# Graph layer with a mixture of experts on one core: 2 KB runs in the transfers that transpose z, and a later place for z's scaling and edge addition

## The chip, the cores and the metric

One core of a Trainium2 chip runs the whole kernel. The time is device microseconds (us) of one execution. Before the change it is 1014.44 us, the median of three runs (1011.22 to 1016.08).

## The reference, cut to what matters

Node features `x` are 10000 rows of 512 numbers; 2500 edges join `src` to `dst`. Two layers are added to `x` one after the other:

```python
def gnn(x, edge_index, W, b):
    row = concat(edge_index[0], loops); col = concat(edge_index[1], loops)
    deg = segment_sum(ones, row)
    norm = deg[row] ** -0.5 * deg[col] ** -0.5
    return relu(segment_sum(norm[:, None] * (x @ W.T + b)[row], col))
def ffn(x):                     # 16 experts and 2 shared ones, 32 wide
    p = softmax(x @ gate_w.T)
    v, i = top_k(p, 4); v = softmax(v)
    combine = einsum('tk,tke->te', v, one_hot(i, 16))
    routed = sum(combine[:, e:e+1] * mlp(x, re_w1[e], re_b1[e], re_w2[e], re_b2[e]) for e in range(16))
    shared = sum(mlp(x, se_w1[j], se_b1[j], se_w2[j], se_b2[j]) for j in range(2)) / 2
    return routed + shared
x = x + gnn(layernorm(x), edge_index, L0_gnn_W, L0_gnn_b)
x = x + ffn(layernorm(x))       # mlp: gelu(x @ w1 + b1) @ w2 + b2
```

## The kernel before

The 10000 nodes are worked on in 20 groups of 500 (4 sub-tiles, j = 0 to 3, of 125 nodes on 125 partitions). A first part of about 160 us sorts out the edges, writes their sums to a table in DRAM (`edge_sums`) and splits the weights into a high and a low part; every product is made of three passes (high by high, low by high, high by low). Then comes the main loop, one **step** for each group. Groups 0 and 1 of the loop are written out, groups 2 to 17 are four rounds of a loop of four steps (each engine has its own loop and its own jump back), and groups 18 and 19 are written out again.

In its step for group g TensorE (`body` of the tensor block) runs: the first expert product (`ffn1`, L1340, 5 blocks of 12 matmuls), the turning of the gate's weights (`turn_comb`, L1379), then the graph product of group g + 1 (`gnn`, L1314, 4 sub-tiles of 12 matmuls) between the matmuls that spread the gate's weights over the hidden rows (`spread_comb`, L1391), then the second expert product (`ffn2`, L1358 and L1367, 4 sub-tiles) with the transposes of the next group's normalised rows between them. Instructions of an engine run in the order of its program; semaphores alone hold engines together.

The change is on the way of **z**, the normalised input of the graph product, of group g + 2. It takes this way in each of the steps 0 to 17:

- ScalarE scales x into `z_tile` (`scale1`, L637, four instructions), between the second and the third `gelu` of the step.
- VectorE adds the gathered edge sums to it (`add_edges`, L956, four), right behind the gate's last operation (`gate_combine`, L1072) and ahead of the operation on `h_hi` (L1122) that the first `spread_comb` waits for.
- VectorE then goes through residual, weighing and rounding work (L991, L996, L1008, L1013) and, behind `residual1(3)`, transposes z in blocks of 32 by 32 into `z_blocks` (`z_turn`, L971, four).
- SyncE issues 16 transfers from `z_blocks` back to `z_tile` that set the blocks in their places (`move_z`, L329, one for each pair a, q). It waits for all four transposes. Behind it on SyncE stand the store of this group's result (`store`, L320) and the load of a later group (`load`, L313).
- ScalarE rounds the moved columns to `zT_hi` (`z_high`, L660, four) as the last work of the step; it waits for all 16 transfers. Its next instruction is `logits_f` (L704), which TensorE needs in the next step.
- VectorE makes the low part `zT_lo` (`z_rest`, L977, four), also as the last work of its step; behind it stand `stats1` (L949, four) and the gate of the next step.

GpSimd (`rows_for`, L502 to L506) sets the gathers of the next edge sums going. It waits until the edge additions of the group before are done (semaphore `z_ready`), and stands behind its own small statistics (`ln2`, the last one at L538). ScalarE's `scale2` (L646), which makes the rows for the next expert product, waits for the same statistics.

The views that the transfers run between:

```python
z_blocks = sb("z_blocks", [128, D // 32, J, 32])
z_cols = z_tile[:, :, :].rearrange("p j d -> p (j d)").rearrange("p (c a j r) -> p c a j r", a=4, j=J, r=32)
```

Of the kernel before, what the change touches and what calls it, by code (L numbers as in the profile page):

```python
# [45 lines left out]
def gnn_moe(nc, x, src, dst, gnn_w, gnn_b, gate_w, re_w1, re_b1, re_w2, re_b2, se_w1, se_b1, se_w2, se_b2, out):  # L46
    N, D = x.shape
# [4 lines left out]
    KC = D // 128  # L52
    J = 4
# [23 lines left out]
    with ctx:  # L77
        def sb(name, shape, dt=F32, scope=ctx):
            return scope.enter_context(nc.sbuf_tensor(name, shape, dt))
# [96 lines left out]
        u_tile = sb("u_tile", [128, J, D])  # L176
        z_tile = sb("z_tile", [128, J, D])
        zT_hi, zT_lo = sb("zT_hi", [128, J, KC, 128], F32R), sb("zT_lo", [128, J, KC, 128], F32R)
        z_blocks = sb("z_blocks", [128, D // 32, J, 32])
        z_cols = z_tile[:, :, :].rearrange("p j d -> p (j d)").rearrange("p (c a j r) -> p c a j r", a=4, j=J, r=32)  # L180
        xn_tile = sb("xn_tile", [128, J, D])
        xT_hi, xT_lo = sb("xT_hi", [128, KC, J, P], F32R), sb("xT_lo", [128, KC, J, P], F32R)
        hid = sb("hid", [128, MC + 1, GN])
# [106 lines left out]
        def _(sp):  # L290
# [32 lines left out]
            def move_z(k, u):  # L323

                g, _, _ = steps(k, u)
                sp.wait_ge(z_blocked, J * (g - 1))
                for a in range(4):
                    for q in range(4):
                        sp.dma_start(z_cols[32 * q:32 * (q + 1), :, a, :, :].rearrange("p c j r -> p c (j r)"),  # L329
                                     z_blocks[32 * a:32 * (a + 1), :, :, :].rearrange("p (c q) j r -> p c q (j r)", q=4)[:, :, q, :]  # L330
                                     ).then_inc(z_moved, 16)

            def first():
# [233 lines left out]
        def _(act):  # L567
            sc = nc.scalar
# [86 lines left out]
            def z_high(k, u, c):  # L655
                g, _, _ = steps(k, u)
                if c == 0:
                    act.wait_ge(z_moved, 256 * (g - 1))
                    act.wait_ge(gnn_done, J * g)
                sc.activation(zT_hi[:, :, c, :].rearrange("p j (a r) -> p a j r", r=32), z_cols[:, c, :, :, :],  # L660
                              ACT.Copy).then_inc(zT_hi_ok, 1)

            def xn_hi(k, u, j):
# [36 lines left out]
            def body(k, u, more=2):  # L700
                g, _, _ = steps(k, u)
                act.wait_ge(ffn1_done, 5 * g + 1)
                after(act, lg_turned, g)
                sc.activation(logits_f[:, :], ps[:, BANK[0], 0:GN], ACT.Copy).then_inc(act_done, 1)  # L704
                after(act, h_lo_ok, 6 * (g - 1) + 1)
                sc.activation(hid[SH0:128, MC, :], ps[SH0:128, BANK[0], 0:GN], ACT.Gelu,
                              bias=b1[SH0:128, MC:MC + 1]).then_inc(act_done, 1)
                act.wait_ge(act_done, 6 * g + 2)
                sc.activation(h_lo[SH0:128, MC, :], hid[SH0:128, MC, :], ACT.Copy)
                sc.activation(h_hi[SH0:128, MC, :], hid[SH0:128, MC, :], ACT.Copy).then_inc(h_hi_ok, 1)  # L710
                gelu(k, u, 0)
                tanh(k, u, 0)
                gelu(k, u, 1)
                tanh(k, u, 1)
                if more == 2:
                    scale1(k, u + 2)
                gelu(k, u, 2)
                gelu(k, u, 3)
                act.wait_ge(comb_turned, g + 1)
                sc.activation(h_hi[0:CW, MC, :], ps[0:CW, SMALL, 0:GN], ACT.Copy).then_inc(h_hi_ok, 1)  # L720
                h_high(k, u, 0)
                h_high(k, u, 1)
                h_high(k, u, 2)
                h_high(k, u, 3)
                if more:
                    scale2(k, u + 1)
                    for j in range(J):
                        xn_hi(k, u + 1, j)
                if more == 2:
                    for c in range(KC):  # L730
                        z_high(k, u + 2, c)
# [5 lines left out]
        def _(dve):  # L737
            v = nc.vector
# [226 lines left out]
            def z_turn(k, u):  # L965

                g, _, _ = steps(k, u)
                after(dve, z_moved, 256 * (g - 2))
                for j in range(J):
                    dve.wait_ge(z_ready, J * g + j + 1)  # L970
                    v.transpose(z_blocks[:, :, j, :], z_tile[:, j, :].rearrange("p (b f) -> p b f", f=32)).then_inc(z_blocked, 1)  # L971

            def z_rest(k, u, c):
                g, _, _ = steps(k, u)
                dve.wait_ge(zT_hi_ok, J * g + c + 1)
                hi = f32(zT_hi[:, :, c, :]).rearrange("p j (a r) -> p a j r", r=32)
                v.tensor_tensor(zT_lo[:, :, c, :].rearrange("p j (a r) -> p a j r", r=32), z_cols[:, c, :, :, :], hi,  # L977
                                ALU.subtract).then_inc(zT_lo_ok, 1)

            def xn_low(k, u, j):  # L980
# [129 lines left out]
            def body(k, u, more=2):  # L1110
                g, _, _ = steps(k, u)
                if more == 2:
                    stats1(k, u + 2)
                gate_probs(k, u)
                dve.wait_ge(h_hi_ok, 6 * g + 1)
                v.tensor_tensor(h_lo[0:SF, MC, :], hid[SH0:128, MC, :], f32(h_hi[SH0:128, MC, :]),
                                ALU.subtract).then_inc(h_lo_ok, 1)
                gate_combine(k, u)
                if more == 2:
                    add_edges(k, u + 2)  # L1120
                dve.wait_ge(h_hi_ok, 6 * g + 2)
                v.tensor_tensor(h_hi[LOW:CW, MC, :], ps[LOW:CW, SMALL, 0:GN], f32(h_hi[LOW:CW, MC, :]),  # L1122
                                ALU.subtract).then_inc(h_lo_ok, 1)
                if more and u:
                    residual1(k, u + 1, 0)
                weigh(k, u, 0)
                weigh(k, u, 1)
                if more and u:
                    residual1(k, u + 1, 1)
                h_low(k, u, 0)  # L1130
                h_low(k, u, 1)
                weigh(k, u, 2)
                weigh(k, u, 3)
                if more:
                    residual1(k, u + 1, 2)
                h_low(k, u, 2)
                h_low(k, u, 3)
                if more:
                    residual1(k, u + 1, 3)
                if more == 2:  # L1140
                    z_turn(k, u + 2)
                residual2(k, u, 0)
                residual2(k, u, 1)
                if more:
                    xn_low(k, u + 1, 0)
                    xn_low(k, u + 1, 1)
                residual2(k, u, 2)
                if more:
                    xn_low(k, u + 1, 2)
                    xn_low(k, u + 1, 3)  # L1150
                residual2(k, u, 3)
                if more == 2:
                    for c in range(KC):
                        z_rest(k, u + 2, c)
# [318 lines left out]
```

## Time and profile before

| what | value |
|---|---|
| median of three runs | 1014.44 us (1011.22 to 1016.08) |
| the profiled execution | 1011.85 us, its span 1010.1 us |
| TensorE matmul | busy 924.8 us, 92% of the span |
| TensorE weight load | busy 745.9 us, 74% |
| VectorE | busy 715.2 us, 71% |
| ScalarE | busy 415.1 us, 41% |
| GpSimd | busy 365.7 us, 36% |
| DMA | 80.53 MB in 88742 packets |

The median is of whole executions; all other numbers are of the one profiled execution. It took 1011.85 us, 1.75 us more than its span, and lies 2.6 us under the median. A matmul is counted as busy until its result is through the pipeline, so consecutive ones overlap and a busy TensorE is not TensorE at its peak. In the rows PE is TensorE's matmul, PEld its weight load, DVE VectorE, ACT ScalarE, POOL GpSimd, SPq the issuing of transfers by SyncE.

### The profile page before, as it was taken

How to read it: one execution, taken by the hardware profiler on the slowest of the kernel's cores; microseconds unless marked ns; L12 is line 12 of the kernel's file. 1: busy time of each engine (PE TensorE's matmuls, PEld its weight loads, DVE VectorE, ACT ScalarE, POOL GpSimd, SP SyncE). 2: the span in 40 equal slices, each digit the busy share in tenths (PEclk: the TensorE clock that was granted, in tenths of full speed). 3: DMA queues.
4: the chain of work that ended last, by engine and by line, in shares of the span. 5: the costliest groups of instructions: out<-in, count | busy, mean ns of one | idle time of the engine just before them, and what ended most of it. 6: DMA issues, size and time to landing. Idle time of an engine off the chain costs nothing.

```text
span 1010.1 us, 14000 instructions
## 1 busy us (share of the span) xinstructions
PE 924.8 (92%) x4224; PEld 745.9 (74%) x4224; DVE 715.2 (71%) x1603; ACT 415.1 (41%) x697; POOL 365.7 (36%) x705
## 2 busy tenths in 40 slices
PE   6458388999999999899999989999998999999997
PEld 6347266788787787688878778877876788788885
DVE  6767766776967769477686857769676686876644
ACT  3363225444353443435254343433434254352431
POOL 8887745314243142423414233241432414231010
PEclk9577778999999999899999999999999999999999
DMA  6755240133151331504224041331514224132111
GB/s 162 183 145 131 61 113 10 34 100 91 42 133 35 98 91 41 134 11 121 51 82 122 21 125 31 101 91 42 132 28 106 46 86 113 30 82 43 41 42 41
DMA packets 88742, 80.53 MB, mean 80 GB/s; under 512 B 39475, under 2 KB 76339, under 8 KB 83664
## 3 DMA queue, kind: packets, MB, share of 16 engines
q1 hardware_dynamic: 62904, 70.12, 27.2%
q0 software_dynamic: 25760, 9.42, 4.4%
q8 instruction: 42, 0.69, 0.3%
q14 instruction: 36, 0.29, 0.1%
HBM read 55.06 MB, written 25.60 MB: 80 GB/s over the span
## 4 chain that ended last, share of the span: by engine, by line
PE 61%; DVE 15%; POOL 8%; issue 6%; SPq 6%; DMA 3%; ACT 1%; DVEq 0%; POOLq 0%
PE ps L1340 20%; PE ps L1314 17%; PE ps L1367 15%; SPq L329 6%; PE ps L1358 2%; PE ps L1295 2%; DMA z_tile<-z_blocks 2%; POOL x_tile L423 2%; PE ps L1391 2%; DVE h_lo L1013 2%; DVE z_blocks L971 1%; DVE zT_lo L977 1%; DVE x_tile L991 1%; DVE st L949 1%; POOL sums L452 1%
## 5 line engine op out<-in xcount | busy, mean ns | idle before, releaser
L484 POOL TENSOR_TENSOR sc<-st 125x4 f32<-125x4 f32 x40 | 10.6, 265 | 510.7 <-DVE st L996 353.3
L1367 PE MATMUL ps<-w_hi,h_hi 128*125 128x512 f32 x320 | 126.3, 395 | 1.1 <-DVE h_lo L1013 1.1
L1340 PE MATMUL ps<-xT_hi,w_hi 128*128 128x500 f32 x400 | 116.0, 405 | 12.2 <-issue 10.5
L1367 PE MATMUL ps<-w_lo,h_hi 128*125 128x512 f32 x320 | 126.1, 394 | 0.0
L1367 PE MATMUL ps<-w_hi,h_lo 128*125 128x512 f32 x320 | 125.8, 393 | 0.0
L1002 DVE TENSOR_TENSOR x_tile<-ps,x_tile 125x512 f32<-125x512 f32 x80 | 54.6, 682 | 99.4 <-PE ps L1367 99.4
L510 POOL DMA_INDIRECT u_tile<-edge_sums,row_idx x80 | 103.2, 1290 | 36.1 <-issue 36.1
L646 ACT ACTIVATE xn_tile<-x_tile,sc 125x512 f32<-125x512 f32 x80 | 58.7, 805 | 137.6 <-POOL sc L538 137.6
L1340 PE MATMUL ps<-xT_hi,w_lo 128*128 128x500 f32 x400 | 109.7, 397 | 0.0
L1340 PE MATMUL ps<-xT_lo,w_hi 128*128 128x500 f32 x400 | 108.0, 392 | 0.0
L678 ACT ACTIVATE h_hi<-hid 128x500 fp32r<-128x500 f32 x80 | 48.3, 624 | 127.7 <-DVE hid L1008 127.7
L1340 PEld LDWEIGHTS ps<-xT_hi,w_hi 128*128 128x128 f32 x400 | 75.4, 194 | 29.6 <-issue 12.2
L1314 PE MATMUL ps<-wg_hi,zT_hi 128*125 128x512 f32 x320 | 91.3, 408 | 1.3 <-DVE x_tile L991 1.3
L1314 PE MATMUL ps<-wg_hi,zT_lo 128*125 128x512 f32 x320 | 90.2, 405 | 0.0
L1340 PEld LDWEIGHTS ps<-xT_hi,w_lo 128*128 128x128 f32 x400 | 77.4, 194 | 16.6
L1314 PE MATMUL ps<-wg_lo,zT_hi 128*125 128x512 f32 x320 | 88.9, 400 | 0.0
L1340 PEld LDWEIGHTS ps<-xT_lo,w_hi 128*128 128x128 f32 x400 | 76.0, 190 | 15.9
L991 DVE SCALAR_TENSOR_TENSOR x_tile<-ps,x_tile 125x512 f32<-125x512 f32 x80 | 54.9, 686 | 33.5 <-PE ps L1314 32.8
L983 DVE TENSOR_TENSOR xT_lo<-ps,xT_hi 128x500 fp32r<-128x500 f32 x80 | 50.6, 674 | 36.7 <-ACT xT_hi L666 34.2
L660 ACT ACTIVATE zT_hi<-z_tile 128x512 fp32r<-128x512 f32 x72 | 39.5, 620 | 87.6 <-DMA z_tile<-z_blocks 87.6
L977 DVE TENSOR_TENSOR zT_lo<-z_tile,zT_hi 128x512 fp32r<-128x512 f32 x72 | 45.0, 686 | 40.4 <-ACT zT_hi L660 40.4
L1314 PEld LDWEIGHTS ps<-wg_hi,zT_lo 128*125 128x125 f32 x320 | 60.6, 189 | 16.4
(208 smaller groups left out, 1809.4 us busy)
## 6 DMA issues: line engine op xcount, KB each, us to landing
z_tile<-z_blocks SPq DMA_DIRECT2D x288, 64.0 KB
x_tile<-in_x SPq DMA_DIRECT2D x20, 896.0 KB
out<-x_tile SPq DMA_DIRECT2D x19, 896.0 KB
edge_sums<-sums SPq DMA_DIRECT2D x4, 672.0 KB
x_tile<-in_x SPq DMA_DIRECT2D x20, 104.0 KB
out<-x_tile SPq DMA_DIRECT2D x19, 104.0 KB
edge_sums<-sums SPq DMA_DIRECT2D x4, 448.0 KB
u_tile<-edge_sums,row_idx POOLq DMA_INDIRECT x80
```

Of the source, the lines that this page charges most:

```text
L329: sp.dma_start(z_cols[32 * q:32 * (q + 1), :, a, :, :].rearrange("p c j r -> p c (j r)"), z_blocks[32 * a:32 * (a + 1), :, :, :].rearrange ...
L510: gp.indirect_dma_start(u_tile[0:P, j, :], None, table, bass.IndirectOffsetOnAxis(row_idx[0:P, j:j + 1], 0), bounds_check=table_end, oob_i ...
L646: sc.activation(xn_tile[0:P, j, :], x_tile[slot][0:P, j, :], ACT.Identity, bias=sc2[0:P, 11, j:j + 1], scale=sc2[0:P, 9, j:j + 1]).then_in ...
L660: sc.activation(zT_hi[:, :, c, :].rearrange("p j (a r) -> p a j r", r=32), z_cols[:, c, :, :, :], ACT.Copy).then_inc(zT_hi_ok, 1)
L678: sc.activation(h_hi[:, m, :], hid[:, m, :], ACT.Copy).then_inc(h_hi_ok, 1)
L977: v.tensor_tensor(zT_lo[:, :, c, :].rearrange("p j (a r) -> p a j r", r=32), z_cols[:, c, :, :, :], hi, ALU.subtract).then_inc(zT_lo_ok, 1)
L983: v.tensor_tensor(xT_lo[:, :, j, :], ps[:, TR[j % 2], 0:KC * P].rearrange("p (c q) -> p c q", q=P), f32(xT_hi[:, :, j, :]), ALU.subtract). ...
L991: v.scalar_tensor_tensor(out=x_j, in0=ps[0:P, BANK[5 + j], :], scalar=0.0, in1=x_j, op0=ALU.max, op1=ALU.add).then_inc(x1_done, 1)
L1002: v.tensor_tensor(x_j, ps[0:P, BANK[9 + j], :], x_j, ALU.add).then_inc(out_ready, 1)
L1314: op = t.matmul(ps[0:P, BANK[5 + j], :], lhs[:, j, c, 0:P], rhs[:, c, :], start=n == 0, stop=n == 3 * KC - 1)
L1340: op = t.matmul(ps[:, BANK[pos], 0:GN], lhs[:, c, m, :], rhs[:, c, :, :].rearrange("p j q -> p (j q)"), start=n == 0, stop=n == 3 * KC - 1)
L1367: op = t.matmul(ps[0:P, BANK[9 + j], :], lhs[:, m, j * P:(j + 1) * P], rhs[:, m, :], start=False, stop=m == MC - 1 and n == 2)
```

## The change

In `z_blocks` and in the moved form of `z_tile` the index that tells transfers apart (q or a) is put outside the index c of the 128-column block. What one transfer moves on a partition was four runs of 128 numbers (512 bytes), and is now one run of 512 numbers (2048 bytes). `z_turn`, `z_high` and `z_rest` read and write the same numbers through the new views. `scale1` stands behind the last `h_high`, ahead of `scale2`; `add_edges` stands behind `residual1(3)`; `z_turn` stands behind `residual2(0)` instead of ahead of it.

```diff
-        z_blocks = sb("z_blocks", [128, D // 32, J, 32])
-        z_cols = z_tile[:, :, :].rearrange("p j d -> p (j d)").rearrange("p (c a j r) -> p c a j r", a=4, j=J, r=32)
+        z_blocks = sb("z_blocks", [128, 4, KC, J, 32])
+        z_cols = z_tile[:, :, :].rearrange("p j d -> p (j d)").rearrange("p (a c j r) -> p a c j r", a=4, j=J, r=32)
...
-                        sp.dma_start(z_cols[32 * q:32 * (q + 1), :, a, :, :].rearrange("p c j r -> p c (j r)"),
-                                     z_blocks[32 * a:32 * (a + 1), :, :, :].rearrange("p (c q) j r -> p c q (j r)", q=4)[:, :, q, :]
+                        sp.dma_start(z_cols[32 * q:32 * (q + 1), a, :, :, :].rearrange("p c j r -> p (c j r)"),
+                                     z_blocks[32 * a:32 * (a + 1), q, :, :, :].rearrange("p c j r -> p (c j r)")
                                      ).then_inc(z_moved, 16)
...
                 tanh(k, u, 1)
-                if more == 2:
-                    scale1(k, u + 2)
                 gelu(k, u, 2)
...
                 h_high(k, u, 3)
+                if more == 2:
+                    scale1(k, u + 2)
                 if more:
                     scale2(k, u + 1)
...
-                    v.transpose(z_blocks[:, :, j, :], z_tile[:, j, :].rearrange("p (b f) -> p b f", f=32)).then_inc(z_blocked, 1)
+                    v.transpose(z_blocks[:, :, :, j, :].rearrange("p q c r -> p c q r"),
+                                z_tile[:, j, :].rearrange("p (c q f) -> p c q f", q=4, f=32)).then_inc(z_blocked, 1)
...
                 gate_combine(k, u)
-                if more == 2:
-                    add_edges(k, u + 2)
                 dve.wait_ge(h_hi_ok, 6 * g + 2)
...
                 if more:
                     residual1(k, u + 1, 3)
                 if more == 2:
+                    add_edges(k, u + 2)
+                residual2(k, u, 0)
+                if more == 2:
                     z_turn(k, u + 2)
-                residual2(k, u, 0)
                 residual2(k, u, 1)
```

On VectorE, in a step of the written-out part, this stands from the gate's last operation to the second sub-tile of the graph residual before the change (`comb` is the gate's result, `hid` the hidden rows of the experts):

```order
L1072 TENSOR_TENSOR comb<-gt,gs 125x4x48
L956 SCALAR_TENSOR_TENSOR z_tile<-u_tile,sc,z_tile 125x512 x4
L1122 TENSOR_TENSOR h_hi<-ps,h_hi 16x500
L991 SCALAR_TENSOR_TENSOR x_tile<-ps,x_tile 125x512
L996 BN_STATS st<-x_tile 125x6
L1008 TENSOR_TENSOR hid<-ps,hid 128x500 x2
L991 SCALAR_TENSOR_TENSOR x_tile<-ps,x_tile 125x512
```

and this with it (a line number is one less or one more because lines were moved):

```order
L1073 TENSOR_TENSOR comb<-gt,gs 125x4x48
L1121 TENSOR_TENSOR h_hi<-ps,h_hi 16x500
L992 SCALAR_TENSOR_TENSOR x_tile<-ps,x_tile 125x512
L997 BN_STATS st<-x_tile 125x6
L1009 TENSOR_TENSOR hid<-ps,hid 128x500 x2
```

The four edge additions are gone from between the gate and the operation on `h_hi`. Further down the same step, around the transposes, before:

```order
L1013 TENSOR_TENSOR h_lo<-hid,h_hi 128x500 x2
L991 SCALAR_TENSOR_TENSOR x_tile<-ps,x_tile 125x512
L996 BN_STATS st<-x_tile 125x6
L971 STREAM_TRANSPOSE z_blocks<-z_tile 128x16x32 x4
L1002 TENSOR_TENSOR x_tile<-ps,x_tile 125x512 x2
L983 TENSOR_TENSOR xT_lo<-ps,xT_hi 128x4x125 x2
```

and with the change:

```order
L1014 TENSOR_TENSOR h_lo<-hid,h_hi 128x500 x2
L992 SCALAR_TENSOR_TENSOR x_tile<-ps,x_tile 125x512
L997 BN_STATS st<-x_tile 125x6
L956 SCALAR_TENSOR_TENSOR z_tile<-u_tile,sc,z_tile 125x512 x4
L1003 TENSOR_TENSOR x_tile<-ps,x_tile 125x512
L971 STREAM_TRANSPOSE z_blocks<-z_tile 128x4x4x32 x4
L1003 TENSOR_TENSOR x_tile<-ps,x_tile 125x512
L984 TENSOR_TENSOR xT_lo<-ps,xT_hi 128x4x125 x2
```

Four edge additions and one residual addition now stand ahead of the transposes. On SyncE, one step of the loop, before:

```order
L329 DMA z_tile<-z_blocks 32x4x128 x16
L320 ISA
L320 DMA out<-x_tile 112x2048
L320 ISA
L320 DMA out<-x_tile 13x2048
```

and with the change:

```order
L329 DMA z_tile<-z_blocks 32x512 x16
L320 ISA
L320 DMA out<-x_tile 112x2048
L320 ISA
L320 DMA out<-x_tile 13x2048
```

The number of transfers and their place among the others stay, and each loses one dimension on both its sides.

## Rows read from the trace of the kernel before

**Rows 1.** The page: busy time by engine, and DMA packets.

```profile
PE 924.8 (92%) x4224; PEld 745.9 (74%) x4224; DVE 715.2 (71%) x1603; ACT 415.1 (41%) x697; POOL 365.7 (36%) x705
...
DMA packets 88742, 80.53 MB, mean 80 GB/s; under 512 B 39475, under 2 KB 76339, under 8 KB 83664
```

**Rows 2.** Windows by engine: one undisturbed step (from L1340 to L1340).

```profile
core 0: us, PE busy (x) PEld busy (x) DVE busy (x) ACT busy (x) POOL busy (x), PEclk, DMA share, GB/s
...
932.69:974.23 41.54, 41.54 (x194) 33.75 (x192) 24.22 (x59) 15.52 (x27) 3.02 (x12) 1.00 0.10 29
```

**Rows 3.** Windows by engine: steps 1 to 4, 7 and 8, 11, 12, 15 to 18.

```profile
204.06:372.20 168.14, 167.61 (x769) 134.35 (x768) 125.84 (x284) 72.74 (x124) 54.67 (x124) 1.00 0.33 80
...
461.76:545.43 83.67, 83.53 (x386) 67.28 (x384) 62.91 (x142) 36.41 (x62) 28.68 (x63) 1.00 0.32 80
...
633.90:675.55 41.65, 41.65 (x193) 33.59 (x192) 31.45 (x71) 18.24 (x31) 13.70 (x31) 1.00 0.31 77
675.55:718.20 42.65, 42.24 (x193) 33.51 (x192) 31.46 (x71) 18.14 (x31) 13.70 (x31) 1.00 0.33 81
...
807.91:974.23 166.32, 166.32 (x770) 134.85 (x768) 118.57 (x272) 70.23 (x120) 36.88 (x98) 1.00 0.24 60
```

**Rows 4.** Windows, first L1340 to first L1358: an undisturbed step, steps 5, 9, 13.

```profile
891.14:917.83 26.69, 26.69 (x122) 21.76 (x120) 22.94 (x58) 13.29 (x23) 5.80 (x14) 1.00 0.16 46
372.20:399.26 27.06, 27.06 (x122) 21.61 (x121) 22.94 (x58) 13.20 (x23) 3.44 (x12) 1.00 0.29 82
545.43:572.82 27.39, 27.23 (x121) 21.52 (x120) 22.94 (x58) 13.19 (x23) 3.45 (x12) 1.00 0.28 81
718.20:745.72 27.52, 27.35 (x122) 21.52 (x121) 22.95 (x58) 13.19 (x23) 3.45 (x12) 1.00 0.28 81
```

**Rows 5.** TensorE's waits for nothing shown, and a window behind one.

```profile
PE ps L1340 <- issue: 10.5, 3, 4.2
...
417.55:422.00 4.45, 4.45 (x11) 3.60 (x12) 2.50 (x4) 2.19 (x4) 0.00 (x0) 0.50 0.72 233
```

**Rows 6.** Timeline of VectorE in step 8 (start, duration, instruction, idle before).

```profile
517.53 2.73 DVE L956 SCALAR_TENSOR_TENSOR z_tile<-u_tile,sc,z_tile 125x512 f32<-125x512 f32 x4
520.38 0.67 DVE L1122 TENSOR_TENSOR h_hi<-ps,h_hi 16x500 fp32r<-16x500 f32 x1
...
532.19 2.47 DVE L971 STREAM_TRANSPOSE z_blocks<-z_tile 128x512 f32<-128x512 f32 x4
534.59 0.65 DVE L1002 TENSOR_TENSOR x_tile<-ps,x_tile 125x512 f32<-125x512 f32 x1
...
539.47 1.26 DVE L983 TENSOR_TENSOR xT_lo<-ps,xT_hi 128x500 fp32r<-128x500 f32 x2 [1.48 <-ACT xT_hi L666]
...
548.77 2.50 DVE L977 TENSOR_TENSOR zT_lo<-z_tile,zT_hi 128x512 fp32r<-128x512 f32 x4 [2.45 <-ACT zT_hi L660]
```

**Rows 7.** Timeline of SyncE, ScalarE, GpSimd and TensorE around it.

```profile
534.70 10.28 SPq L329 DMA_DIRECT2D z_tile<-z_blocks  x16
...
527.90 1.21 ACT L678 ACTIVATE h_hi<-hid 128x500 fp32r<-128x500 f32 x2 [3.42 <-DVE hid L1008]
536.03 2.94 ACT L646 ACTIVATE xn_tile<-x_tile,sc 125x512 f32<-125x512 f32 x4 [6.91 <-POOL sc L538]
...
548.11 2.19 ACT L660 ACTIVATE zT_hi<-z_tile 128x512 fp32r<-128x512 f32 x4 [5.06 <-DMA z_tile<-z_blocks]
...
535.93 0.18 POOL L502 COPY row_idx<-table_row 125x4 uint32 x1
...
559.88 0.65 PE L1379 MATMUL ps<-ident,comb 125*128 125x125 f32 x4 [0.17 <-DVE comb L1072]
```

**Rows 8.** Timeline of ScalarE: first use of z in steps 7, 11 and 12.

```profile
462.75 2.20 ACT L660 ACTIVATE zT_hi<-z_tile 128x512 fp32r<-128x512 f32 x4 [3.40 <-DMA z_tile<-z_blocks]
...
635.94 2.20 ACT L660 ACTIVATE zT_hi<-z_tile 128x512 fp32r<-128x512 f32 x4 [4.46 <-DMA z_tile<-z_blocks]
...
678.68 2.20 ACT L660 ACTIVATE zT_hi<-z_tile 128x512 fp32r<-128x512 f32 x4 [5.51 <-DMA z_tile<-z_blocks]
```

**Rows 9.** SyncE's transfers by line: issue time in ns (min/median/max), first and last start.

```profile
L329 SPq DMA_DIRECT2D z_tile<-z_blocks x288: 592/601/1860, 193.3 to 932.3; - x144
...
L377 SPq DMA_DIRECT2D out<-x_tile x8: 316/360/404, 998.1 to 1007.7; - x8
...
L351 SPq DMA_DIRECT2D w_n<-in_L_ffn_se_w x2: 517/557/597, 127.3 to 127.9; - x2
...
L307 SPq DMA_DIRECT2D edge_sums<-sums x16: 304/442/1243, 53.8 to 112.2; - x16
```

More of the change, by code:

```diff
@@ L659, in z_high @@
                     act.wait_ge(gnn_done, J * g)
-                sc.activation(zT_hi[:, :, c, :].rearrange("p j (a r) -> p a j r", r=32), z_cols[:, c, :, :, :],
+                sc.activation(zT_hi[:, :, c, :].rearrange("p j (a r) -> p a j r", r=32), z_cols[:, :, c, :, :],
                               ACT.Copy).then_inc(zT_hi_ok, 1)
@@ L976, in z_rest @@
                 hi = f32(zT_hi[:, :, c, :]).rearrange("p j (a r) -> p a j r", r=32)
-                v.tensor_tensor(zT_lo[:, :, c, :].rearrange("p j (a r) -> p a j r", r=32), z_cols[:, c, :, :, :], hi,
+                v.tensor_tensor(zT_lo[:, :, c, :].rearrange("p j (a r) -> p a j r", r=32), z_cols[:, :, c, :, :], hi,
                                 ALU.subtract).then_inc(zT_lo_ok, 1)
```

## The prediction

> **What bounds the kernel now.** I read the page first, then windows of single steps, then the timeline around z, then SyncE's transfers by line. The page shows a TensorE that is nearly always busy [rows 1], so a step is as long as TensorE's own work unless something holds it. An undisturbed step is 41.54 us with TensorE busy throughout and its granted clock full [rows 2]. All that can be won by moving other engines' work is what the steps take beyond that. Twelve steps without a loop's jump take 168.14, 83.67, 41.65, 42.65 and 166.32 us [rows 3]; less 4, 2, 1, 1 and 4 times 41.54 they are 1.98, 0.59, 0.11, 1.11 and 0.16 over, 3.95 us together. The six steps next to the three jumps back (5 and 6, 9 and 10, 13 and 14) are over by 18.5 us in all, but most of this is another thing: TensorE waits 10.5 us in three waits for nothing that the profile shows, and then works at half of its full clock, 1.2 instead of 2.4 GHz, for about 4.5 us each time [rows 5]. What is of the same kind as in the other steps shows in the part from the first expert product to the start of the second: 26.69 us undisturbed, 27.06, 27.39 and 27.52 in steps 5, 9 and 13 [rows 4], 1.9 us over together. So **5.9 us** in all are lost to something within the steps.
>
> What it is: in step 8 the four transposes of z end at 534.66, SyncE issues its 16 transfers in 10.28 us, and ScalarE, which had been idle 5.06 us for them, begins on z at 548.11 [rows 6, 7]. The next step had begun at 545.43 (the boundary of the windows); I call the difference, 2.68 us, the **arrival** of z. ScalarE's logits and VectorE's low part (548.77), statistics and gate all stand behind it in their queues, and TensorE finds the gate's result late at 559.88 [rows 6, 7]. The arrival was 0.99 us in step 7, 2.04 in step 11 and 3.13 in step 12 [rows 8]; step 11 lost 0.11 us and step 12 lost 1.11 [rows 3]. So up to about 2.0 us an arrival is free, and beyond it each us costs one. The 15 arrivals at steps without a jump ahead of them lie from 0.99 to 3.13, mean 2.20; put into this rule they give 5.4 us, near the 5.9 measured.
>
> **The change, part by part.** *Edge additions and scaling moved.* The four additions (2.73 us) leave the stretch between the gate and the operation on `h_hi`, which began right behind them at 520.38 [rows 6] and is what the first spreading matmul needs. About 0.3 us of a late step's loss lies there. The additions now stand ahead of the transposes, and so does one residual addition of 0.65 us. The transposes begin 2.73 + 0.65 = 3.38 us later, at 535.57 instead of 532.19 in step 8. The scaling costs VectorE no wait: ScalarE's last `h_high` is over at 529.11 and it then sat idle 6.91 us until 536.03 [rows 7]; four scalings of together 2.93 us (as the same four on xn took 2.94) fit in, ending at 532.05, each ahead of its addition.
>
> What else is queued behind the moved work: the second residual addition now follows the transposes at about 538.1 instead of 537.3, done at 538.8; the next operation there waited for ScalarE until 539.47 anyway [rows 6], so 0.7 us of cover are left. GpSimd's next gathers wait for the edge additions, which now end at 534.92; its row copy ran at 535.93 behind its statistics [rows 7], so 1.0 us is left. Both are costed at nothing; if the cover is gone, each us goes to the next group's transposes (xT) or to the gathers, which have most of a step to land. The store is next on SyncE, and waits for the last residual addition after the step's end, so earlier or equal issues cost it nothing. Transposes and roundings handle the same number of elements in the same blocks: nothing, with no reason for a gain.
>
> *Transfers with 2 KB runs.* The 16 issues are spaced by 0.601 us each [rows 9] plus 0.04 between them (10.28 / 16 = 0.643). The trace of before shows no transfer from SBUF to SBUF with one run on each side. Nearest rows: transfers out of SBUF, 304 ns at the least for sums with three dimensions on one side, 360 ns for result rows of 2 KB, also two-dimensional; and 557 ns for 64 rows of 2 KB that come in behind a larger transfer [rows 9]. The bounds are 304 and 601 ns (nothing gained). I take **350 ns**, near the result rows, since these have the form and the run length that z gets, and left SBUF as z does. Then 16 issues take 16 x 0.39 = 6.2 us, 4.1 less than now, and the arrival of z is 3.38 - 4.1 = 0.7 us earlier. The time from the last issue to ScalarE's start was 548.11 - 544.98 = 3.1 us here [rows 7]; I leave it as it is. Of the 88742 packets 76339 are under 2 KB and 39475 under 512 B [rows 1], and the difference, 36864, is just 288 transfers of 128 runs; this becomes 9216. That could shorten the tail, which I keep as a reserve.
>
> The Trainium skill (DMA: Bandwidth & Descriptors, section Why small descriptors are slow (HBM only)) says that transfers between two SBUF places do not suffer from short runs. By that rule the fewer runs buy nothing in moving the bytes; no row here can show it yet, and it makes a rival below.
>
> *Sum.* With arrivals 0.7 us earlier, 15 arrivals lie between 0.3 and 2.4; the rule leaves 0.4 to 0.6 us of loss, and the part behind the gate is gone besides. 5.9 - 0.5 = 5.4 us are won: 1011.85 - 5.4 = 1006.4 against the profiled execution. That execution lies 2.6 us under the median; the same difference from the median gives 1014.44 - 5.4 = **1009.0 us**. More than 5.9 us can come only from the jumps (their 16.6 us are TensorE's idle time and slow clock, at which fewer packets might nibble; I take 3 us either way at most). This case's own range is 1003 to 1013.
>
> **The rivals.** *The issue does not get shorter.* If SyncE's 0.60 us belongs to a transfer with SBUF on both sides and not to its three dimensions, only the later place is left. For it: transfers with three dimensions on their DRAM side were issued in 304 ns [rows 9], so a third dimension by itself cost them nothing. Against it: in those the SBUF side is one run, while z's has three dimensions on both sides. The arrival is then 3.38 us later: 15 x (2.20 + 3.38 - 2.0) = 53.7 us of loss instead of 5.9, some 4.5 us more in the three steps behind a jump, and 0.3 us a step less behind the gate (-4.5): +48, **1062 us**. It decides from an issue of 0.39 us on: 16 x (0.39 + 0.04) = 6.9 = 10.28 - 3.38. Should waits of 3 us cost the clock as the jumps do, up to 35 us more. This rival is the side where the kernel gets slower. The rule of the Trainium skill (DMA: Bandwidth & Descriptors) named above would end here too, its chance being the 0.27 of this case.
>
> *A shortening that is too small.* At about 0.42 us an issue (between the 360 and the 557 ns rows) 16 take 7.4 us and z arrives 0.5 us later: 15 x (2.20 + 0.5 - 2.0) = 10.5, 11.5 with the two early ones left at none, less 5.9, less about 3 behind the gate: +2 to +6, **1018 us**.
>
> *The transfers do not bound it.* If what counts is the tail, in which the gathers share the DMA engines, faster issues only pile up there: arrivals as now, a loss as now less the 3 us behind the gate: 1011 to 1015, **1014 us**. For it: the tail is already 3.1 us. Against it: the transfers move 64 KB each 0.64 us with DMA time to spare (mean share 0.32 in these steps [rows 3]).
>
> **How the numbers follow.** Shorter issues as costed: 0.52. No shortening: 0.27. Too small a shortening: 0.12. Bound by the tail: 0.09. What a measurement of this kernel can tell from no change is about 0.5%, 5.1 us. The first case lies just at that border: of its 0.52 I give 0.31 to faster, 0.20 to the same and 0.01 to slower. Too small a shortening gives 0.01, 0.06 and 0.05; the tail 0.01, 0.08 and 0. No shortening is slower throughout. Together faster 0.33, same 0.34, slower 0.33. The time is that of the likeliest case, 1009.0 us. To leave out no more than 2 in 10 the range must reach from 1003 into the case without shortening, to its sum with 3 us for the uncertain part: **1003 to 1065**; outside are the slow clock and longer waits.
>
> **What would show it.** Right: L329 at about 350 ns each, 16 of them in 6 to 6.5 us; transposes starting 3.4 us later against the step; ScalarE's start on z at 0.3 to 2.4 us behind each step's start; steps without a jump at 41.5 to 41.7 us, no wait of L1379 for `comb`; ScalarE's idle time ahead of L646 cut from 6.9 to about 4 us; TensorE's waits at the jumps unchanged. Wrong: L329 at 0.6 us and TensorE waiting for logits or the gate by some 3 us in each step; or 350 ns issues with a tail of 4 us or more; or new waits of xT's low part (L984) or of the gathers.

## The result and the profile after

The changed kernel takes 1047.87 us (median of 4 runs, 1047.05 to 1049.25) beside 1015.18 us for the kernel before on the same chip: ratio 1.0328, 95% interval 1.0307 to 1.0349. It is 33 us slower, where 5 us faster was forecast as the likeliest. The profiled execution took 1049.25 us, its span is 1047.5 us, 37.4 us more than that of before.

The page after: busy time by engine, and packets (compare [rows 1]).

```profile
PE 925.0 (88%) x4224; PEld 737.9 (70%) x4224; DVE 713.6 (68%) x1603; ACT 415.9 (40%) x697; POOL 396.3 (38%) x705
...
DMA packets 61094, 80.53 MB, mean 77 GB/s; under 512 B 39475, under 2 KB 39475, under 8 KB 56016
```

TensorE's matmuls, VectorE and ScalarE do the same work in the same time. GpSimd alone is busy for longer, 396.3 us instead of 365.7, with the same 705 instructions: 30.6 us more. The 36864 packets of 512 bytes became 9216 of 2 KB.

Windows after: step 17, which no jump and no late z touches, and its part from the first L1359 on (`ffn2`); compare [rows 2, 4].

```profile
926.40:969.67 43.27, 41.83 (x193) 33.59 (x192) 31.35 (x71) 18.25 (x31) 10.63 (x26) 1.00 0.19 50
953.07:969.67 16.60, 15.16 (x73) 11.91 (x72) 11.07 (x18) 6.27 (x10) 4.77 (x12) 1.00 0.21 49
```

The same part of step 17 before, from the bounds in [rows 2, 4]:

```profile
917.83:932.69 14.86, 14.86 (x73) 11.99 (x72) 8.52 (x14) 4.95 (x8) 3.02 (x12) 1.00 0.33 63
```

So a step that should be 41.5 us is 43.27, and all of it is in `ffn2`: 16.60 instead of 14.86, with TensorE idle for 1.44 of it. What it waits for is in its waits after:

```profile
PE ps L1296 <- ACT xn_tile L646: 25.1, 18, 1.5
...
PE ps L1341 <- issue: 10.7, 3, 4.3
...
PE ps L1380 <- DVE comb L1073: 4.7, 12, 2.0
...
PE ps L1341 <- ACT logits_f L704: 2.2, 5, 0.6
```

The first wait is new, and comes in all 18 steps that have edge additions: the transposes of the next normalised rows (`turn_xn`) wait for ScalarE's `scale2`. The waits at the jumps are as before [rows 5]. ScalarE in turn waits for GpSimd, as the timeline of step 8 shows (compare [rows 6, 7]). VectorE after:

```profile
548.16 2.72 DVE L956 SCALAR_TENSOR_TENSOR z_tile<-u_tile,sc,z_tile 125x512 f32<-125x512 f32 x4
550.80 0.68 DVE L1003 TENSOR_TENSOR x_tile<-ps,x_tile 125x512 f32<-125x512 f32 x1
551.40 2.48 DVE L971 STREAM_TRANSPOSE z_blocks<-z_tile 128x512 f32<-128x512 f32 x4
```

GpSimd after:

```profile
548.39 0.57 POOL L484 TENSOR_TENSOR sc<-st 125x4 f32<-125x4 f32 x1 [16.46 <-DVE st L997]
548.92 0.70 POOL L485 TENSOR_TENSOR sc<-st 125x4 f32<-125x4 f32 x1
549.58 0.70 POOL L486 TENSOR_TENSOR sc<-st 125x4 f32<-125x4 f32 x1
550.36 0.58 POOL L488 TENSOR_TENSOR sc<-sc 125x4 f32<-125x4 f32 x1
550.89 0.19 POOL L489 TENSOR_TENSOR sc<-sc,inv 125x4 f32<-125x4 f32 x1
...
553.51 0.20 POOL L538 TENSOR_TENSOR sc<-zero,sc 125x4 f32<-125x4 f32 x1
```

The same chain before:

```profile
532.42 0.20 POOL L484 TENSOR_TENSOR sc<-st 125x4 f32<-125x4 f32 x1 [16.71 <-DVE st L996]
532.58 0.21 POOL L485 TENSOR_TENSOR sc<-st 125x4 f32<-125x4 f32 x1
532.73 0.21 POOL L486 TENSOR_TENSOR sc<-st 125x4 f32<-125x4 f32 x1
533.01 0.20 POOL L488 TENSOR_TENSOR sc<-sc 125x4 f32<-125x4 f32 x1
...
535.79 0.20 POOL L538 TENSOR_TENSOR sc<-zero,sc 125x4 f32<-125x4 f32 x1
```

While VectorE makes its four additions (548.16 to 550.88), each of GpSimd's four small operations takes about as long as one addition; the first one behind them is at 0.19 us again. Start to start they stand 0.53, 0.66 and 0.78 us apart instead of 0.16, 0.15 and 0.28, so this isn't a matter of how a duration is recorded. The chain from the start of L484 to the end of L538 is 5.32 us instead of 3.57, **1.75 us more**. Beside transposes and beside additions that read one operand from PSUM (L1003) GpSimd is not held up.

ScalarE and SyncE after:

```profile
553.74 2.93 ACT L646 ACTIVATE xn_tile<-x_tile,sc 125x512 f32<-125x512 f32 x4 [5.84 <-POOL sc L538]
...
566.18 2.20 ACT L660 ACTIVATE zT_hi<-z_tile 128x512 fp32r<-128x512 f32 x4 [5.42 <-DMA z_tile<-z_blocks]
...
553.91 10.04 SPq L329 DMA_DIRECT2D z_tile<-z_blocks  x16
```

SyncE's transfers by line after (compare [rows 9]):

```profile
L329 SPq DMA_DIRECT2D z_tile<-z_blocks x288: 512/591/1817, 196.8 to 970.5; - x144
```

The issue of a transfer went from 601 to 591 ns, so 16 take 10.04 us instead of 10.28. The arrival of z in step 9 is 566.18 - 563.17 = 3.01 us, where 563.17 is that step's first L1341.

Summed over the steps 1 to 18, read from the first matmul of each part (17 of these steps have the edge additions, step 18 has none): `ffn2` 308.6 us instead of 278.3 (+30.3), the part up to `comb` 268.8 instead of 261.9 (+6.9), the part between 228.1 instead of 230.0 (-1.9). With step 0 (+3.2) and what is ahead of it (-1.1) that is the whole difference of the spans.

### The profile page after: what moved, and what is told of

Read it like the earlier page. It is cut to its first block, busy times and chain, and to the rows that moved or that the text cites. A ratio compares the mean times of both kernels' runs of the same rounds, so it can differ in the third digit from the quotient of the medians.

```text
span 1047.5 us, 14000 instructions
## 1 busy us (share of the span) xinstructions
PE 925.0 (88%) x4224; PEld 737.9 (70%) x4224; DVE 713.6 (68%) x1603; ACT 415.9 (40%) x697; POOL 396.3 (38%) x705
## 4 chain that ended last, share of the span: by engine, by line
PE 33%; DVE 31%; SPq 12%; issue 9%; POOL 8%; DMA 4%; ACT 2%; DVEq 1%; POOLq 0%; ACTq 0%
SPq L329 12%; PE ps L1315 11%; PE ps L1341 10%; PE ps L1368 5%; DVE h_lo L1014 4%; DVE z_tile L956 4%; DVE x_tile L992 3%; DMA z_tile<-z_blocks 3%; DVE z_blocks L971 3%; DVE zT_lo L978 3%; DVE st L949 2%; DVE hid L1009 2%; POOL x_tile L423 2%; DVE st L997 2%; PE ps L1237 1%
## 5 line engine op out<-in xcount | busy, mean ns | idle before, releaser
L484 POOL TENSOR_TENSOR sc<-st 125x4 f32<-125x4 f32 x40 | 17.2, 429 | 518.3 <-DVE st L997 347.5
L1341 PE MATMUL ps<-xT_hi,w_hi 128*128 128x500 f32 x400 | 115.6, 403 | 14.7 <-issue 10.7
L1341 PE MATMUL ps<-xT_hi,w_lo 128*128 128x500 f32 x400 | 109.2, 395 | 0.0
L1341 PE MATMUL ps<-xT_lo,w_hi 128*128 128x500 f32 x400 | 107.8, 391 | 0.0
L1341 PEld LDWEIGHTS ps<-xT_hi,w_hi 128*128 128x128 f32 x400 | 74.6, 191 | 34.6 <-issue 12.9
L1003 DVE TENSOR_TENSOR x_tile<-ps,x_tile 125x512 f32<-125x512 f32 x80 | 54.4, 680 | 62.6 <-PE ps L1368 62.6
L1341 PEld LDWEIGHTS ps<-xT_hi,w_lo 128*128 128x128 f32 x400 | 76.8, 192 | 16.3
L1341 PEld LDWEIGHTS ps<-xT_lo,w_hi 128*128 128x128 f32 x400 | 76.0, 190 | 16.1
L673 ACT ACTIVATE hid<-ps,b 128x500 f32<-128x500 f32 x80 | 54.1, 677 | 47.2 <-PE ps L1341 46.7
```

Source lines behind the costliest of these rows:

```text
L673: sc.activation(hid[:, m, :], ps[:, BANK[1 + m], 0:GN], ACT.Gelu, bias=b1[:, m:m + 1]).then_inc(act_done, 1)
L1003: v.tensor_tensor(x_j, ps[0:P, BANK[9 + j], :], x_j, ALU.add).then_inc(out_ready, 1)
L1341: op = t.matmul(ps[:, BANK[pos], 0:GN], lhs[:, c, m, :], rhs[:, c, :, :].rearrange("p j q -> p (j q)"), start=n == 0, stop=n == 3 * KC - 1)
```

## The experiments

Theory A: the loss is GpSimd's. VectorE's edge additions read both operands from SBUF; beside them GpSimd's small operations are held up, its second statistics end 1.75 us later, and `scale2` and `turn_xn` with them; the layout is near neutral because the issue price stayed. The rivals are a costly layout (B), ScalarE's scalings in front of `scale2` (C), and VectorE's own queue being longer (D).

**Layout alone.** The kernel before with the new views of `z_blocks` and `z_tile`, in the transfers, the transposes and the roundings too, and nothing moved.

```diff
-        z_blocks = sb("z_blocks", [128, D // 32, J, 32])
+        z_blocks = sb("z_blocks", [128, 4, KC, J, 32])
...
-"p (c a j r) -> p c a j r"
+"p (a c j r) -> p a c j r"
```

> The kernel before with the new layout of z_blocks and z_cols alone, nothing moved. Theory A (the loss of the change comes from the additions now running beside GpSimd's second statistics, whose small operations they stretch from 0.20 to 0.6-0.7 us; the layout is close to neutral, since the issue of a transfer stayed at 0.59 us): 1010 to 1016 us, GpSimd's L484 to L488 at 0.20 us, no wait of the xn transposes, steps of 41.5 to 42.7 us. Rival B (the layout itself costs, by strided reads on ScalarE and VectorE or by slower transfers): 1020 us or more. Had the forecast been right that issues get shorter, 1009.

Measured: 1009.98 us beside 1014.51, ratio 0.9953 (0.9936 to 0.9970). GpSimd's operations are at 0.20 us and TensorE has no wait for the rows that `scale2` makes. B is out: the layout wins about 4.5 us in the medians (the two profiled spans are 1.9 us apart). How, with issues only 0.24 us shorter in all: the mean arrival of z over the steps 1 to 18 is 1.43 us instead of 1.86 (a shorter issue and a shorter time from the last issue to ScalarE's start, the *tail*, together), and most steps lie close to the 2 us that are free. By the prediction's arrival rule the loss falls from 5.4 to 2.0 us, which is 3.4 of the 4.5; the rest stays open. Step 8 (its end is the arrival in step 9, 1.40 instead of 2.68) in windows:

```profile
503.15:545.05 41.90, 41.90 (x194) 33.62 (x193) 31.46 (x71) 18.14 (x31) 13.71 (x31) 1.00 0.30 80
```

**Order alone.** The old layout with the moves of `scale1`, `add_edges` and `z_turn`.

> The kernel before with the old layout and only the moves of scale1, add_edges and z_turn. Theory A: all of the loss is here, 1047 to 1052 us, ffn2's part of a step 16.6 us instead of 14.84, GpSimd's L484 to L488 at 0.57 to 0.70 us in the second statistics. Rival B (the layout makes the loss): about 1015 to 1025.

Measured: 1052.80 us, ratio 1.0376 (1.0351 to 1.0400). The whole loss is in the order; the changed kernel, with the new layout besides, has 1.0328, so the layout wins some 5 us here too. GpSimd's first statistics operation, over all 40 of both kinds:

```profile
L484 POOL TENSOR_TENSOR sc<-st 125x4 f32<-125x4 f32 x40 | 17.2, 430 | 519.7 <-DVE st L996 345.9 <-DVE st L949 170.6 <-DVE s_node L932 3.1
```

Before, this group had a mean of 265 ns; one of the 40 took 2.72 us there, which comes up again below.

**Scalings back.** The changed kernel with `scale1` in its old place.

```diff
                 tanh(k, u, 1)
+                if more == 2:
+                    scale1(k, u + 2)
                 gelu(k, u, 2)
...
-                if more == 2:
-                    scale1(k, u + 2)
                 if more:
                     scale2(k, u + 1)
```

> The changed kernel with scale1 back in its old place; additions and transposes stay late. Theory A: the additions are what counts, 1046 to 1049 us with the same wait of the xn transposes (1.4 us each step). Rival C (the scalings now stand ahead of scale2 on ScalarE and delay it): 1015 to 1030 and no such wait.

Measured: 1051.95 us, ratio 1.0369 (1.0343 to 1.0395). C is out. By the ratios this kernel is 4 us slower than the changed one, a little above the 1046 to 1049 us expected, but the two intervals overlap, so the difference is not shown to be real. The part from `comb` to `ffn2` is 2.4 us longer in the profiled execution; there ScalarE's `h_hi` again stands behind the scalings. The wait itself is the same:

```profile
PE ps L1296 <- ACT xn_tile L646: 25.2, 18, 1.5
```

**Four spare additions.** The layout-only kernel, and ahead of `z_turn`:

```diff
+                if more == 2:
+                    after(dve, extra, J * g)
+                    for j in range(J):
+                        v.scalar_tensor_tensor(out=spare[0:P, j, :], in0=x_tile[(u + 2) % XS][0:P, j, :], scalar=0.5, in1=z_tile[0:P, j, :],
+                                               op0=ALU.mult, op1=ALU.add).then_inc(extra, 1)
                 if more == 2:
                     z_turn(k, u + 2)
```

> The layout-only kernel with four more additions of the same kind and size (two SBUF operands, into a spare tile) behind residual1(3), the real ones in their old place; the outputs don't depend on the four. z gets 2.7 us later than in the layout-only kernel. Theory A: GpSimd's L484 to L488 beside them take 0.57 to 0.70 us instead of 0.20, its statistics end 1.75 us later, the xn transposes wait 1.4 us in each step, and the time is 1043 to 1050. Rival D (any VectorE work of 2.7 us at this place does it, by delaying VectorE's own queue): the same total, but GpSimd's operations at 0.20 us.

**Four spare transposes.** The same place, the same time of VectorE, one SBUF operand:

```diff
+                        v.transpose(spare[:, j, :].rearrange("p (b f) -> p b f", f=32), z_tile[:, j, :].rearrange("p (b f) -> p b f", f=32)).then_inc(extra, 1)
```

> The layout-only kernel with four more 32x32 block transposes of z (into a spare tile) behind residual1(3), 2.5 us of VectorE time in the place where the run before had four additions; the outputs don't depend on them. Theory A (additions with two SBUF operands hold GpSimd up, transposes do not, since in the kernel before the transposes ran beside the same statistics at 0.20 us): GpSimd at 0.20 us, no wait of the xn transposes; only z is 2.5 us later, which costs up to 2.5 us in each of 15 steps: 1035 to 1055 by the arrival rule. Rival D (any VectorE work there stretches the path to xn): the wait of 1.4 us as with the additions.

Measured: additions 1043.33 us, ratio 1.0284 (1.0259 to 1.0309); transposes 1033.74 us, 1.0184 (1.0149 to 1.0219), just below the 1035 to 1055 expected. This pair tells A from D. With the additions, GpSimd in the timeline of the spare ones (VectorE's L1147 from 545.74 to 548.23):

```profile
545.97 0.51 POOL L487 TENSOR_TENSOR sc<-st 125x4 f32<-125x4 f32 x1 [16.82 <-DVE st L1000]
546.44 0.65 POOL L488 TENSOR_TENSOR sc<-st 125x4 f32<-125x4 f32 x1
547.04 0.65 POOL L489 TENSOR_TENSOR sc<-st 125x4 f32<-125x4 f32 x1
547.77 0.52 POOL L491 TENSOR_TENSOR sc<-sc 125x4 f32<-125x4 f32 x1
```

and TensorE's wait is back:

```profile
PE ps L1304 <- ACT xn_tile L649: 21.0, 18, 1.2
```

With the transposes the group of GpSimd's first operation is where it was before, and TensorE has no wait for the rows of `scale2`; what it waits for is the late z (9.0 us for ScalarE's logits, 6.4 us for `comb`):

```profile
L487 POOL TENSOR_TENSOR sc<-st 125x4 f32<-125x4 f32 x40 | 10.6, 265 | 534.0 <-DVE st L1000 354.0 <-DVE st L952 177.3 <-DVE s_node L935 2.8
```

The `ffn2` parts of the steps 1 to 18 sum to 304.4 us with the additions and 279.7 with the transposes (278.3 before). The transposes cost in the part up to `comb` instead, 280.2 against 261.9. Additions and transposes delay z alike, but in that part it costs the transposes' kernel 18 us and the additions' kernel 3: where each step is 1.5 us longer for another reason, z has that time back. The mean arrival is 3.16 us with the transposes and 2.21 with the additions. The pair also shows that a late z alone, with GpSimd undisturbed, already costs this kernel 1.8%.

**What an issue costs.** Three kernels from the layout-only one. Transfers from `z_blocks` to a DRAM scratch, and from DRAM to `z_tile`, 32 partitions by 2 KB both:

```diff
-                        sp.dma_start(z_cols[32 * q:32 * (q + 1), a, :, :, :].rearrange("p c j r -> p (c j r)"),
+                        sp.dma_start(scratch[32 * a:32 * (a + 1), 512 * q:512 * (q + 1)],
                                      z_blocks[32 * a:32 * (a + 1), q, :, :, :].rearrange("p c j r -> p (c j r)")
```

> The layout-only kernel whose 16 transfers of 32 partitions by 2 KB go from z_blocks to a DRAM scratch tensor instead of to z_tile; left out: z is not put in its places. Theory E (SyncE's 0.59 us is the price of a transfer with SBUF on both sides): 0.32 to 0.40 us each, as the result rows. Rival F (it is the price of this shape, 32 partitions): 0.59 us.

> The layout-only kernel whose 16 transfers fill the same parts of z_tile (32 partitions by 2 KB) from rows of x in DRAM; left out: z is not put in its places, other numbers stand there. Theory E (both sides SBUF make the price): 0.33 to 0.45 us each, as the loads of x. Rival F (the shape makes it): 0.59 us.

And four transfers that cover all partitions:

```diff
-                    for q in range(4):
-                        sp.dma_start(z_cols[32 * q:32 * (q + 1), a, :, :, :].rearrange("p c j r -> p (c j r)"),
+                        sp.dma_start(z_cols[:, a, :, :, :].rearrange("p c j r -> p (c j r)"),
+                                     z_blocks[:, a, :, :, :].rearrange("p c j r -> p (c j r)")
```

> The layout-only kernel with 4 transfers of 128 partitions by 2 KB from z_blocks to z_tile, on the same partitions, instead of 16 of 32; the same bytes; left out: the blocks are not carried to their partitions. The price is per transfer: 4 issues of about 0.6 us, 2.5 us in all, z arrives before the next step begins, no step loses to it, and the time is 5 to 6 us under the kernel before, 1009 to 1011. If the price went by descriptors or bytes: 4 issues of 2.4 us and the time as before. If the tail of the transfers bound the arrival: little change too.

In the first two z itself is left out, and in the third its blocks are not carried to their partitions. Measured, SyncE's transfers by line in the three, in this order:

```profile
L330 SPq DMA_DIRECT2D scratch<-z_blocks x288: 309/427/1870, 194.7 to 926.1; - x144
```

```profile
L329 SPq DMA_DIRECT2D z_tile<-in_x x288: 311/421/1637, 194.8 to 925.8; - x144
```

```profile
L328 SPq DMA_DIRECT2D z_tile<-z_blocks x72: 470/603/616, 195.0 to 919.3; - x72
```

With one side in DRAM the same shape is issued in 427 or 421 ns (16 of them in 7.4 and 7.3 us), with both sides in SBUF in 591 or 603, whether 32 or 128 partitions, one run or four. So the price belongs to the pair of SBUF sides (E), less cleanly than expected: the DRAM ones lie above the 0.32 to 0.40 us named for the first, and a load of weights from DRAM had a median of 557 ns [rows 9], which this doesn't explain. Four wide transfers take 2.42 us to issue and the time is 1007.11 us, ratio 0.9916 (0.9890 to 0.9942): that is what z without its 16 issues would give, about 8 us, where 5 to 6 were expected. The two kernels with a DRAM side, one run each, took 1007.63 and 1007.61 us beside 1015.94: 16 issues in 7.4 us give nearly as much.

**Transposes cut by q.** The layout-only kernel; each transpose makes all blocks of one q, and SyncE issues that q's four transfers behind it. The placed z needs a buffer of its own, since transfers now start while `z_tile` is still read; it lies over the two input buffers of b2, which the loop doesn't use.

```diff
-                sp.wait_ge(z_blocked, J * (g - 1))
-                for a in range(4):
-                    for q in range(4):
+                for q in range(4):
+                    sp.wait_ge(z_blocked, J * (g - 2) + q + 1)
+                    for a in range(4):
...
+                dve.wait_ge(z_ready, J * (g + 1))
+                for q in range(4):
+                    v.transpose(z_blocks[:, q, :, :, :].rearrange("p c j r -> p j c r"),
+                                z_tile[:, :, :].rearrange("p j (c q f) -> p j c q f", q=4, f=32)[:, :, :, q, :]).then_inc(z_blocked, 1)
```

> The layout-only kernel, additions and scaling in their old places, with the four transposes cut by q instead of by j (each makes the blocks of all j for one q), and a buffer of its own for the placed z (over the two b2 buffers that are not used any more), so that SyncE can issue the first four transfers behind the first transpose. Theory: the issue begins 1.8 us earlier, z arrives at mean -0.4 us instead of 1.4 behind the step's start, nothing is left to lose: 1007 to 1010. Rival: the last transfers still follow the last transpose by 12 issues only if issue is the bound; if the transposes by q read four separate pieces and cost more than 0.61 us each, or the tail is what counts, about 1010 as the layout-only kernel.

**ScalarE issues four of the sixteen**, behind `h_high(3)`, in addition:

```diff
                 h_high(k, u, 3)
+                if more == 2:
+                    move_first(k, u + 2)
                 if more:
                     scale2(k, u + 1)
```

> The run before with the first four transfers issued by ScalarE in the time in which it waits for GpSimd's second statistics (idle from 529.1 to 536.0 in the trace of before); SyncE issues 12. Theory (0.6 us a transfer on each issuing engine, in parallel): arrival another 1.9 us or more earlier, time 1006 to 1009, at the level of the kernel with four wide transfers (1007.1). Rival: the two issuing engines share what makes the 0.6 us, so that 16 still take 9.5 us, or ScalarE's own issues last past 536 and delay xn: 1010 or more.

Measured: 1005.92 us, ratio 0.9938 (0.9922 to 0.9955) by q, a little under the 1007 to 1010 expected; 1006.65 us, 0.9946 (0.9927 to 0.9966) with ScalarE's help. The first is the fastest kernel here that computes the whole result, some 7 us under the kernel before and, by the ratios, some 40 under the changed one. Mean arrivals are -0.52 and -2.35 us, and steps of both are at the undisturbed length; step 17 by q:

```profile
885.75:927.29 41.54, 41.54 (x194) 33.77 (x193) 31.45 (x71) 17.70 (x31) 8.94 (x26) 1.00 0.21 54
```

ScalarE's four transfers took 2.69 us beside SyncE's twelve in 7.49, so issuing in parallel works, but an arrival below 2 us is worth no more, as the arrival rule says: z 1.8 us earlier brought nothing that these runs can tell.

**Additions beside the memset.** Four spare additions behind `residual2(0)`, both operands from x in SBUF.

> The layout-only kernel with four spare additions with two SBUF operands behind residual2(0), where GpSimd goes on from the end of its statistics to the memset of u_tile; the outputs don't depend on them. Theory A1 (only GpSimd's reading of SBUF is held up): the small operations of the statistics that fall beside them take 0.5 to 0.7 us, the memset (writes only) stays at 1.80. Rival A2 (any SBUF access of GpSimd is held up): the memset takes 2.4 us or more.

Measured in one run: 1027.28 us. GpSimd in the timeline, with VectorE's spare additions (L1150) from 540.87 to 543.35:

```profile
539.85 1.01 POOL L499 TENSOR_TENSOR sc<-sc,neg_half 125x4 f32<-125x4 f32 x1
540.93 0.67 POOL L537 TENSOR_TENSOR sc<-sc 125x4 f32<-125x4 f32 x1
541.68 0.52 POOL L539 TENSOR_TENSOR sc<-sc 125x4 f32<-125x4 f32 x1
542.28 0.52 POOL L541 TENSOR_TENSOR sc<-zero,sc 125x4 f32<-125x4 f32 x1
542.75 0.64 POOL L505 COPY row_idx<-table_row 125x4 uint32 x1
543.34 1.80 POOL L506 MEMSET u_tile<- 125x2048 f32 x1
```

The small operations that now lie beside the additions, and the copy (0.18 us before), are stretched, and no longer the ones ahead of them (L487 to L497 at 0.20 us): it moves with the additions. The memset started just as they ended, so A1 and A2 are not told apart. TensorE waits for the rows of `scale2` in 18 steps again, 13.5 us in all.

**In the trace of the kernel before.** It has the same thing in two other places. In step 7 GpSimd makes the first statistics while VectorE makes the small part of `h_lo`, a plain TENSOR_TENSOR with both inputs in SBUF:

```profile
469.31 0.70 DVE L1116 TENSOR_TENSOR h_lo<-hid,h_hi 64x500 fp32r<-64x500 f32 x1
```

```profile
469.27 0.20 POOL L490 TENSOR_TENSOR sc<-sc,half 125x4 f32<-125x4 f32 x1
469.55 0.51 POOL L492 TENSOR_TENSOR sc<-sc 125x4 f32<-125x4 f32 x1
```

One small operation is stretched so in 17 of the steps. And once, ahead of the loop, one operation lasts through a whole long instruction of this kind, while the next one lies beside a TENSOR_TENSOR with one input in PSUM and isn't stretched:

```profile
111.94 2.82 DVE L934 TENSOR_TENSOR w_lo<-w_n,w_hi 128x2560 fp32r<-128x2560 f32 x1
114.67 1.28 DVE L914 TENSOR_TENSOR wg_lo<-ps,wg_hi 128x512 fp32r<-128x512 f32 x2
```

```profile
112.09 2.72 POOL L484 TENSOR_TENSOR sc<-st 125x4 f32<-125x4 f32 x1 [3.13 <-DVE s_node L932]
114.77 0.20 POOL L485 TENSOR_TENSOR sc<-st 125x4 f32<-125x4 f32 x1
```

So it isn't the kind of instruction (addition or transpose) that counts: with the same VectorE operation it is the place of its inputs.

## Why the prediction was wrong

*What bounds the kernel* and the arrival rule held. An arrival up to 2.0 us is free and each us beyond costs about one: kernels with mean arrivals of 1.43 and -0.52 us lie 4.5 and 7 us under the kernel before, and at -2.35 us nothing is left to win. Put into the rule, the arrivals of the kernel before, of the spare additions, of the changed kernel and of the spare transposes give 5.4, 9.1, 13.4 and 22.4 us; ahead of `ffn2` the steps 1 to 18 are 5.5, 9.0, 10.5 and 25.9 us longer than in the kernel with transposes by q. The 5.9 us that I called lost within the steps are what the best kernel got back, and a little over.

*The step that failed: what is queued behind the moved work.* For GpSimd the prediction asked only which semaphore it waits for, found 1.0 us of cover and costed the additions at nothing there. They cost by where they stand in time: beside them GpSimd's statistics take 1.75 us longer. `scale2` had not a microsecond to give, and `ffn2` grew by 1.74 us in each step with edge additions, 30.3 us over the steps 1 to 18. The pair of spare additions and spare transposes shows the cause. The Trainium skill states it (SBUF — State Buffer, section Who interferes with whom): a VectorE instruction with two SBUF inputs contends with a GpSimd instruction that reads SBUF, and one with at most one SBUF input, outside the modes that use two ports, does not. The traces agree on both halves: 0.57 to 0.70 us beside additions, 0.20 beside transposes and beside operations with one input in PSUM. The edge additions themselves ran while GpSimd was idle before, but the trace of the kernel before could have shown it all the same: its L492 at 0.51 us and its one L484 at 2.72 us lie beside VectorE instructions with two SBUF inputs.

*The term that was mis-sized: the issue.* I took 350 ns and it is 591; the rival in which it does not get shorter was right in its mechanism (both sides in SBUF) and had 0.27. The size came from the low end of its rows: of the transfers of `sums` the least, 304 ns, was taken as a bound, while their median was 442 [rows 9], near the 427 measured here with a DRAM side, and above the 390 from which the rival decides. This term alone would have made the kernel slower: with z 2.5 us later and GpSimd undisturbed (the spare transposes) the ratio is 1.0184. The Trainium skill (DMA: Bandwidth & Descriptors, section Why small descriptors are slow (HBM only)) says that short runs are no burden between SBUF places. This is nearly borne out: with the layout alone the tail is 2.27 us instead of 2.39 in the mean, and z arrives 0.43 us earlier in all.

*That rival's time, 1062 us, came out at 1048* because its sum took steps of 41.5 us and a tail as before. Means over the steps 0 to 17: the transposes begin 3.6 us later against their step, the step is 2.1 us longer (1.7 of it `ffn2`), the tail is 1.76 us instead of 2.39, and so the arrival rose by 0.8 us only, from 1.86 to 2.64. It costs 6.9 us in the part up to `comb` instead of some 50. Why the tail is shorter stays open; it is as short (1.72 us) with the order alone. So the kernel is slow for a reason that none of my cases had, and the reason hides most of the one that I had priced. That 1047.87 us lies inside the stated range of 1003 to 1065 is luck in so far as the range reached there for the rival's sake, whose sum had no such wait. The gain behind the gate came, 1.9 us over the steps 1 to 18 where I had 4.5.

*The scaling's move* was free, as argued: ScalarE was idle ahead of `scale2` before and is after (5.84 us in step 8), and undoing the move won nothing.

## What to carry to other kernels

Ask of a moved VectorE instruction not only who waits for it, but what GpSimd does while it runs: with two SBUF operands it held each small GpSimd operation up for as long as one addition, with one it did not. Where a chain of small GpSimd operations is on the path, put such work elsewhere, or count one VectorE duration per operation.

When sixteen small transfers bound a path, look at the price of one issue and at when the first may start, and not at the runs: cutting the producer along the transfers' own index won here what there was to win, and a second issuing engine on top of it added nothing.

When two losses lie in one loop, a longer step gives the later one its time back, so their prices don't add.

## What the runs showed of the hardware

- SyncE is busy about 0.59 to 0.60 us with a transfer from SBUF to SBUF (32 partitions by four 512-byte runs: 601 ns; 32 by 2 KB: 591; 128 by 2 KB: 603), and 421 to 427 ns (309 to 311 at the least) where one side of the 32 by 2 KB is in DRAM. ScalarE's issues of it take 611 ns in the median and run beside SyncE's.
- GpSimd's operations on 125 x 4 numbers, 0.20 us alone, take 0.51 to 0.70 us beside VectorE additions with two SBUF operands of 125 x 512 (four take 2.48 to 2.72 us), and one took 2.72 us beside a single instruction with two SBUF operands of 128 x 2560 (2.82 us).
- TensorE's clock behind the three jumps of the changed kernel, in windows from the first matmul on; TensorE had stood still for 2.88, 4.29 and 3.56 us. After the first it kept its full clock (2.4 GHz), after the others it had about half of it (1.2 GHz), as before the change [rows 5]. The 1.4 us waits of each step left it at 1.00 (step 17 above).

```profile
429.66:433.00 3.34, 3.34 (x15) 2.80 (x16) 0.79 (x2) 1.46 (x3) 0.00 (x0) 1.00 0.78 226
611.69:615.00 3.31, 3.31 (x8) 2.72 (x9) 1.59 (x3) 2.19 (x4) 0.00 (x0) 0.50 0.90 282
793.39:797.00 3.61, 3.61 (x9) 2.94 (x10) 1.79 (x3) 2.19 (x4) 0.00 (x0) 0.54 0.90 283
```
